# Fewer idle TensorE products at the head of an eleven-stage kernel: eleven for fourteen, and one for two behind the first condition products

## The chip, the cores and the metric

One Trainium2 chip, eight cores. Every core runs the same program on its own element of the batch; the cores exchange nothing. The metric is the device time of the slowest core in microseconds (us).

## The reference

Four transformer layers in a row on x of 8 x 128 x 128 (batch, tokens, channels), 16 heads of 8 channels, float32. Cut to what matters here:

```
# layer 0, first half; context and condition go to all four layers
mod = silu(t_emb) @ ada_w + ada_b            # shift, scale, gate vectors
xm1 = ln(x) * (1 + scale_sa) + shift_sa      # normalise, then modulate
q, k, v = split(xm1 @ qkv_w + qkv_b)         # 16 heads of 8
x = x + gate_sa * (softmax(q k^T * SCALE) v @ sa_proj_w + sa_proj_b)
# then: cross attention to 77 context rows, GELU MLP
# layer 1: attention in shifted windows of 64, attention to the top 16 of 77, gated MLP
# layer 2: rotary attention with a mask, cross attention, GELU MLP
# layer 3: attention to prototypes, three routed experts, gate; returns x + delta
```

## The kernel before, in words

Each core holds its 128 x 128 activation and all weights in on-chip memory. The layers are written out as eleven phases, one after the other; each engine has its own instruction stream in program order, and semaphores tie the streams together. Nothing reorders the work: what stands first on an engine runs first.

The head of the program, which the change touches, runs like this.

- SyncE issues the loads one after the other: FIRST (the condition vector, the biases, the identity), the two modulation weight blocks of phase 0 (`w0_ada`, L512), the q, k, v weights (`w0_qkv`, L513), and then all else. ScalarE issues the load of x.
- GpSimd clears `zero_b` (L530), one column of zeros.
- TensorE waits for `zero_b` and then multiplies zeros by zeros: `idle(n)` issues n products of a 128 x 128 zero block and 128 x 512 zeros into a bank of PSUM that nobody reads (L852). They compute nothing and wait for nothing.
- Then TensorE waits for FIRST, for `w0_ada` and for silu(condition), and makes the two condition products (L870; each is a float32 product of one column, shown as two passes in the trace), then further idle products (`IDLE["cols"]`), then the transpose of the normalised x (`transpose_xn`, L982), then two idle products (`IDLE["modulate"][0]`), and then the projections to k, q and v (L995, L1000, L1013).
- Meanwhile VectorE takes the statistics of x (L1454, L1459), GpSimd the reciprocal root (L541), VectorE the normalised XN (L1465). VectorE then reads the condition products into PRM (L1496, L1504; `read_cols`), and once the transpose is there it writes HT, the modulated and transposed activation (L1483; `modulate`), for which the projections wait.

The lines concerned:

```
IDLE = {"start": 14,
        "cols": 2,
...
            pe.wait_ge(zeros_ready, 1)
            idle(IDLE["start"])
            pe.wait_ge(loaded["first"], 16)
            for p, kind in enumerate(PHASES):
                setup(p)
                idle_bank = BQ if p in QK_AT else IDLE_BANK
                if p:
                    idle(IDLE["norm"].get(p, 0), idle_bank)
                elif kind in NORMED:
                    idle(IDLE["cols"])
```

`setup(0)` makes the condition products of phase 0; `IDLE["start"]` and `IDLE["cols"]` are used nowhere else.

Of the kernel before, what the change touches and what calls it, by code (L numbers as in the profile page):

```python
# [100 lines left out]
for _i, (_n, _l) in enumerate(ROWS):  # L101
# [5 lines left out]

IDLE = {"start": 14,  # L110
        "cols": 2,
        "norm": {3: 1, 4: 1, 6: 1, 7: 1},
        "modulate": {0: 2, 1: 3, 2: 3, 7: 0},
        "maxima": {ROPE: 2, TOP: 2},
# [33 lines left out]
def qk_chunks(p):  # L148

    return sum(n for q, n in QK_AT.values() if q == p)  # L150
# [6 lines left out]
def qk_products(p):  # L157

    return sum(n + has_query_bias(q) for at, (q, n) in QK_AT.items() if at <= p)
# [34 lines left out]
def build(nc, first, x, ctx_t, tables, rows, key_mask0, key_mask2, self_mask, w_dram, out):  # L194
# [4 lines left out]
    with ctx:  # L199
# [648 lines left out]
        def _(pe):  # L848
            def idle(n, at=IDLE_BANK):

                for _ in range(n):
                    pe.matmul(bank(at, 0, 512), zero_b[:, :].broadcast_to([P, P]),  # L852
                              zero_b[:, :].broadcast_to([P, 512]), start=True, stop=True)
# [331 lines left out]
            def open_y(p):  # L1185
                carry_x(p)
                if out_bias(p) is not None:
                    add_bias(p)
# [69 lines left out]
# [10 lines that stand above are left out]
                if p in OPENED_EARLY:  # L1268
                    carry_x(p)
                    add_bias(p)  # L1270
                if kind in NORMED:
# [5 lines left out]
                    elif p != PROTO_AT:  # L1277
                        idle(IDLE["modulate"].get(p, 1), idle_bank)
                if kind in HEADS:
# [3 lines left out]
                    if p in QK_AT:  # L1283
                        pe.wait_ge(qk_ready, qk_products(p))
                    idle(IDLE["scores"].get(p, 0), 3)
                    if not qk_chunks(p):
# [6 lines left out]
                    if kind in CTX:  # L1293
                        open_y(p)
                    idle(IDLE["maxima"].get(kind, 0), BQ)
                    if kind == TOP:
# [681 lines left out]
```

## Time and profile before

| | |
|---|---|
| three timed runs, slowest core | 112.19 us median (112.17 to 112.37) |
| the profiled execution: its time, and its span on the slowest core | 111.75 us, 110.0 us |
| spans of the eight cores | 109.1 to 110.0 us |
| TensorE busy | 93.8 us of 110.0 (85%), 747 products, 55 of them idle ones |
| VectorE, ScalarE, GpSimd busy | 72.6, 60.2, 37.7 us |

The span runs from the first to the last instruction of a core; the profiled execution's time lies 1.75 us above its longest span. The rows are from core 0, the slowest core of that execution, unless a group names another. A row of the timeline gives start and length in us, then engine, line, operation, output from inputs; a busy TensorE product's length is modelled and overlaps its neighbours, so that its rate is read from the distance of starts.

### The profile page before, as it was taken

Reading aid. Unit: us, or ns where it says so; the run is one execution under the profiler, and the core shown is the slowest. Engines: PE = TensorE matmul, PEld = TensorE weight load, DVE = VectorE, ACT = ScalarE, POOL = GpSimd, SP = SyncE. Lnnn points to the kernel's source line nnn. Section 1 sums busy time; section 2 is a strip of 40 time slices with the busy share of each in tenths; the row PEclk is TensorE's granted clock in tenths of the full one; section 3 lists DMA queues with packets and bytes.
Section 4 is the critical chain, followed back from the end, with each engine's and each line's share of the span. In section 5 each row is a group of like instructions: output and inputs, shape, how many; then the busy total and the mean of one; then the engine's idle time right before and its main releaser. Section 6 shows DMA issues by size and latency. Waiting matters only on the chain.

```text
span 110.0 us, 2166 instructions; the slowest of 8 cores (109.1 to 110.0 us)
## 1 busy us (share of the span) xinstructions
PE 93.8 (85%) x747; PEld 63.6 (58%) x747; DVE 72.6 (66%) x289; ACT 60.2 (55%) x188; POOL 37.7 (34%) x67
## 2 busy tenths in 40 slices
PE   6999788879899888999765899799689988996980
PEld 2365366357674546747533598364457656795970
DVE  6626984659353586489999658466974885553372
ACT  5604971177565795134467365655951393655760
POOL 8700796025201039503697040210994050201000
PEclk9999999999999999999999999999999999999999
DMA  4895999998300000000000000000000000000000
GB/s 88 161 261 158 305 333 329 369 310 296 140 0 6 0 0 0 0 6 0 0 3 3 0 0 0 6 0 0 0 0 6 0 3 0 0 0 0 6 0 27
DMA packets 2174, 7.74 MB, mean 70 GB/s; under 512 B 753, under 2 KB 1521, under 8 KB 1777
## 3 DMA queue, kind: packets, MB, share of 16 engines
q1 hardware_dynamic: 2016, 7.52, 22.2%
q8 instruction: 6, 0.10, 0.3%
q10 hardware_dynamic: 146, 0.07, 0.2%
q14 instruction: 6, 0.05, 0.1%
HBM read 7.53 MB, written 0.07 MB: 69 GB/s over the span
## 4 chain that ended last, share of the span: by engine, by line
PE 47%; ACT 18%; issue 13%; DVE 10%; POOL 9%; POOLq 1%; DVEq 0%; ACTq 0%
ACT E L722 9%; PE PS L852 8%; PE PS L1160 5%; ACT EC L722 5%; PE PS L1055 3%; POOL rstd L541 3%; PE PS L1135 3%; POOL taken L588 3%; PE PS L1195 3%; POOL EC L592 2%; PE PS L1212 2%; PE PS L1220 2%; PE PS L982 2%; PE PS L1204 2%; ACT HE L777 2%
## 5 line engine op out<-in xcount | busy, mean ns | idle before, releaser
L852 PE MATMUL PS<-zero_b 128*128 128x512 bf16 x55 | 18.3, 429 | 0.9 <-POOL zero_b L530 0.9
L541 POOL TENSOR_TENSOR rstd<-mean_var,minus_half 128x1 f32<-128x1 f32 x10 | 5.6, 563 | 26.1 <-DVE mean_var L1459 26.1
L722 ACT ACTIVATE E<-PS,MX 128x128 f32<-128x128 f32 (+1 forms) x44 | 11.4, 378 | 4.2 <-DVE MX L1602 3.1
L599 POOL TENSOR_TENSOR HS<-E 128x256 f32<-128x256 f32 (+1 forms) x9 | 5.7, 637 | 15.0 <-ACT E L722 15.0
L666 ACT ACT_TABLE_LOAD x8 | 10.3, 1283 | 0.1
L852 PEld LDWEIGHTS PS<-zero_b 128*128 128x128 bf16 x55 | 6.4, 125 | 6.0 <-issue 4.4
L1608 DVE TENSOR_REDUCE MX<-PS 128x4 f32<-128x308 f32 (+2 forms) x18 | 8.7, 531 | 1.7 <-PE PS L1055 0.7
L722 ACT ACTIVATE EC<-PS,MX 128x77 f32<-128x77 f32 x28 | 6.4, 367 | 4.8 <-DVE MX L1608 4.8
L671 ACT ACTIVATE X<-PS 128x128 f32<-128x128 f32 x9 | 2.5, 278 | 11.2 <-DVE stats L1457 11.2
L1465 DVE TENSOR_SCALAR XN<-X,mean_var,rstd 128x128 f32<-128x128 f32 x10 | 3.8, 384 | 7.1 <-POOL rstd L541 7.1
L1657 DVE COPY PT<-PS 128x512 f32<-128x512 f32 (+2 forms) x9 | 5.8, 653 | 1.8 <-PE PS L1116 1.7
L1457 DVE BATCH_NORM_STATS2 stats<-PS 128x6 f32<-128x128 f32 x9 | 2.7, 299 | 6.5 <-PE PS L1195 3.6
L599 POOL TENSOR_TENSOR HS<-EC 128x156 f32<-128x156 f32 x7 | 3.6, 514 | 9.7 <-ACT EC L722 9.7
L1116 PE MATMUL PS<-FIRST,EC 128*77 128x128 f32 x36 | 5.4, 279 | 1.6 <-POOL EC L592 1.2
L1116 PE MATMUL PS<-FIRST,E 128*128 128x128 f32 x30 | 5.1, 285 | 1.8 <-ACT E L722 1.8
L677 ACT ACTIVATE QT<-PS,FIRST 128x128 f32<-128x128 f32 x4 | 1.5, 368 | 9.1 <-PE PS L993 5.5
L1116 PEld LDWEIGHTS PS<-FIRST,EC 128*77 128x77 f32 x36 | 4.1, 147 | 3.2 <-DVE left_b L1634 1.7
L588 POOL TENSOR_SCALAR taken<-left_b 128x308 f32<-128x308 f32 (+1 forms) x4 | 3.5, 885 | 6.4 <-DVE left_b L1634 6.4
L1160 PE MATMUL PS<-PT,VC 77*32 77x128 f32 x96 | 4.3, 280 | 1.6 <-ACT PT L746 1.6
L739 ACT ACTIVATE E<-PS,MX 128x77 f32<-128x77 f32 x16 | 4.3, 322 | 2.1 <-DVE left_a L1622 2.1
L1116 PEld LDWEIGHTS PS<-FIRST,E 128*128 128x128 f32 x30 | 3.2, 141 | 3.8 <-ACT E L722 3.6
L746 ACT ACTIVATE PT<-PS 77x512 f32<-77x512 f32 (+2 forms) x9 | 5.2, 576 | 0.0
(253 smaller groups left out, 238.9 us busy)
## 6 DMA issues: line engine op xcount, KB each, us to landing
W<-in_w SPq DMA_DIRECT2D x1, 2052.5 KB, 22.8
W<-in_w SPq DMA_DIRECT2D x1, 1920.0 KB, 13.1
W<-in_w SPq DMA_DIRECT2D x1, 1600.0 KB, 17.2
W<-in_w SPq DMA_DIRECT2D x1, 832.0 KB, 7.5
W<-in_w SPq DMA_DIRECT2D x1, 256.0 KB, 5.7
W<-in_w SPq DMA_DIRECT2D x1, 192.0 KB, 4.1
W<-in_w SPq DMA_DIRECT2D x1, 128.0 KB, 3.5
TABLES<-in_tables SPq DMA_DIRECT2D x1, 128.0 KB, 13.0
```

Of the source, the lines that this page charges most:

```text
L541: pool.tensor_tensor(rstd[:, :], mean_var[:, 1:2], minus_half[:, :], ALU.pow).then_inc(rstd_done.sem, 1)
L588: pool.tensor_scalar(taken[:, c, 0:h1, :], left_b[:, c, 0:h1, :], 0.5 * REPLACED, None, ALU.is_le).then_inc(taken_ready.sem, 1)
L599: pool.tensor_tensor(HS[:, c, :, 0:m], exps_of(p, c, 0, m), exps_of(p, c, m, 2 * m), ALU.add).then_inc(half_sum.sem, 1)
L666: act.activation(table_probe[:, 3 + p:4 + p], table_probe[:, 0:1], func)
L722: ins = act.activation(dst[:, j, :], scores_at(p, c, j, j + 1), ACT.Exp, bias=MX[:, c, j:j + 1])
L739: ins = act.activation(E1[:, c, j, :], bank(c, j * NC, j * NC + NC), ACT.Exp, bias=MX[:, c, j:j + 1])
L746: act.activation(dst, src, ACT.Copy).then_inc(pt_ready[c].sem, 1)
L852: pe.matmul(bank(at, 0, 512), zero_b[:, :].broadcast_to([P, P]), zero_b[:, :].broadcast_to([P, 512]), start=True, stop=True)
L1116: ins = pe.transpose(bank(c, j * P, j * P + P, n), src[:, c, j, 0:n], ident)
L1160: ins = pe.matmul(PS[32 * j:32 * j + 32, BO, 0:P], values_of(vals, c, j)[0:n, :], PT[0:n, c, j, :], start=start, stop=stop, skip_group_che ...
L1608: dve.tensor_reduce(MX[:, c, :], bank(c, 0, CH * n).rearrange("p (h k) -> p h k", h=CH), AX.X, ALU.max, negate=True).then_inc(max_done.sem, 1)
L1657: dve.tensor_copy(dst, src).then_inc(pt_ready[c].sem, 1)
```

## The change

Two numbers of the table `IDLE` change, and nothing else does:

```
-IDLE = {"start": 14,
-        "cols": 2,
+IDLE = {"start": 11,
+        "cols": 1,
         "norm": {3: 1, 4: 1, 6: 1, 7: 1},
```

The head of TensorE's stream before, up to the first scores (L852 are the idle products, L870 the condition products, L982 the transpose of the normalised x, L995 to L1013 the projections):

```order
L852 MATMUL PS<-zero_b 128x512 x14
L870 MATMUL PS<-silu_cond,W 128x1 x2
L852 MATMUL PS<-zero_b 128x512 x2
L982 MATMUL PS<-FIRST,XN 128x128
L852 MATMUL PS<-zero_b 128x512 x2
L995 MATMUL PS<-HT,W 128x128
L1000 MATMUL PS<-HT,W 128x128
L1013 MATMUL PS<-W,HT 128x128
```

The same stretch now:

```order
L852 MATMUL PS<-zero_b 128x512 x11
L870 MATMUL PS<-silu_cond,W 128x1 x2
L852 MATMUL PS<-zero_b 128x512
L982 MATMUL PS<-FIRST,XN 128x128
L852 MATMUL PS<-zero_b 128x512 x2
L995 MATMUL PS<-HT,W 128x128
L1000 MATMUL PS<-HT,W 128x128
L1013 MATMUL PS<-W,HT 128x128
```

Three products are gone ahead of the condition products and one between these and the transpose. All other rows of TensorE, and all rows of the four other engines, are the same.

## Rows read from the trace of the kernel before

**Rows 1.** Spans of cores 0, 1, 5 and 6, with mean granted clock.
```profile
core 0: 110.0 us, clock 1.000
core 1: 109.7 us, clock 1.000
core 5: 109.9 us, clock 1.000
core 6: 109.1 us, clock 1.000
```

**Rows 2.** Chain that ended last, core 0, from start: start, length, piece.
```profile
0.88 5.48 PE PS L852 x14
6.36 0.34 PE PS L870 x4
6.70 0.46 PE PS L852 x2
7.15 0.12 PE PS L982
...
7.30 0.42 DVE HT L1483
...
20.08 0.65 PE PS L852 x3
```

**Rows 3.** Timeline, first condition products of cores 0, 1, 5, 6, in order.
```profile
6.20 0.50 PE L870 MATMUL PS<-silu_cond,W 128*128 128x1 f32 x4
5.95 0.50 PE L870 MATMUL PS<-silu_cond,W 128*128 128x1 f32 x4
6.21 0.50 PE L870 MATMUL PS<-silu_cond,W 128*128 128x1 f32 x4
5.41 0.50 PE L870 MATMUL PS<-silu_cond,W 128*128 128x1 f32 x4
```

**Rows 4.** Idle products, core 0, windows 0.8:3.7, 5.4:6.0, 8:100 (ns min/median/max, starts).
```profile
L852 PE MATMUL PS<-zero_b x7: 609/634/634, 0.9 to 3.4; 128*128 128x512 bf16 x7
...
L852 PE MATMUL PS<-zero_b x4: 380/380/584, 5.1 to 6.0; 128*128 128x512 bf16 x4
...
L852 PE MATMUL PS<-zero_b x37: 376/379/392, 19.9 to 95.3; 128*128 128x512 bf16 x37
```

**Rows 5.** Timeline of TensorE in core 6, the fourteen products.
```profile
0.88 4.69 PE L852 MATMUL PS<-zero_b 128*128 128x512 bf16 x14 [0.88 <-POOL zero_b L530]
```

**Rows 6.** Stretch 2 to 3 us, core 0: busy by engine, granted clock (1.00), DMA.
```profile
2.00:3.00 1.00, 1.00 (x4) 0.31 (x3) 0.91 (x2) 0.65 (x2) 1.00 (x3) 1.00 1.31 245
```

**Rows 7.** Timeline, VectorE in core 0, last row: XN in core 5.
```profile
4.77 0.70 DVE L1465 TENSOR_SCALAR XN<-X,mean_var,rstd 128x128 f32<-128x128 f32 x1 [0.74 <-POOL rstd L541]
...
6.74 0.16 DVE L1496 TENSOR_TENSOR PRM<-PS,FIRST 128x2 f32<-128x2 f32 x1 [1.26 <-PE PS L870]
6.93 0.15 DVE L1504 TENSOR_SCALAR PRM<-PRM 128x1 f32<-128x1 f32 x1
7.30 0.41 DVE L1483 TENSOR_SCALAR HT<-PS,PRM 128x128 f32<-128x128 f32 x1 [0.22 <-PE PS L982]
...
5.06 0.70 DVE L1465 TENSOR_SCALAR XN<-X,mean_var,rstd 128x128 f32<-128x128 f32 x1 [0.74 <-POOL rstd L541]
```

**Rows 8.** Issue of `w0_ada` and `w0_qkv`, and their us to landing, core 0.
```profile
1.14 0.42 SPq L512 DMA_DIRECT2D W<-in_w  x1
...
1.61 0.42 SPq L513 DMA_DIRECT2D W<-in_w  x1
...
W<-in_w SPq DMA_DIRECT2D x1, 192.0 KB, 4.1
W<-in_w SPq DMA_DIRECT2D x1, 128.0 KB, 3.5
```

**Rows 9.** Timeline of TensorE, core 0: projections k and q.
```profile
7.77 0.49 PE L995 MATMUL PS<-HT,W 128*128 128x128 f32 x2
8.09 0.39 PE L1000 MATMUL PS<-HT,W 128*128 128x128 f32 x2
```

## The prediction

> **What bounds the kernel now.** I read the spans of the cores first, then the chain that ended last, then TensorE's timeline at the head core by core, then the single durations of the idle products, and last what else the head waits for.
>
> The chain begins with the fourteen idle products: 5.48 us, then 0.34 us of condition products, 0.46 us for the two idle products behind them, 0.12 us of the transpose, and then HT on VectorE [rows 2]. No wait for a load or another engine stands between these pieces, so the head is bound by the length of TensorE's own stream, most of which computes nothing.
>
> The cores show that the head counts in full. The condition products start at 6.20, 5.95, 6.21 and 5.41 us in cores 0, 1, 5 and 6 [rows 3], and the spans are 110.0, 109.7, 109.9 and 109.1 us [rows 1]. Span less start is 103.80, 103.75, 103.69 and 103.69: a core that leaves the head 0.8 us earlier ends 0.8 us earlier or a little more. Nothing in the 104 us behind it takes that back, no load either, although the loads don't wait for TensorE.
>
> Why the heads differ is in the durations. In core 0 the seven products that start up to 3.4 us take 609 to 634 ns; of those that start from 5.1 to 6.0 us the first takes 584 and the other three 380; behind 8 us all 37 take 376 to 392 [rows 4]. The granted clock of the stretch from 2 to 3 us reads 1.00 all the same [rows 6], so that column doesn't show the low clock at the start; the spacing does. Three products in a row at the short duration add 0.65 us to the chain [rows 2], 0.217 us each, which is 512 columns at 2.4 GHz. With three such ahead of 6.20 the eleventh product ends at 6.20 - 0.65 = 5.55, so that the first eleven are (5.55 - 0.88)/11 = 0.425 us apart, 512 columns at 1.2 GHz. In core 0, then, the clock rose within the eleventh product, near its end, some 4.6 us after the first started. Core 6 starts at 0.88 us too, and its fourteen take 4.69 us instead of 5.48 [rows 5]: n products at the wide spacing, with 0.425n + 0.217(14 - n) = 5.41 - 0.88, make n = 7.2, and the rise some 3.1 us after the start. The slowest core sets the time, and cores 0 and 5 stand for it: eleven products at the wide spacing and three at the narrow one.
>
> **The change, term by term** (against the profiled execution: 111.75 us, span 110.0; the timed median is 0.44 above it, and I carry the difference over).
>
> Three products ahead of the condition products. In cores 0 and 5 the last three stand at the narrow spacing: -3 x 0.217 = -0.65 us. The condition products would then start at 6.20 - 0.65 = 5.55 us. They need `w0_ada`, which lands at 1.14 + 3.5 = 4.6 us [rows 8]: no wait.
>
> One product between condition products and transpose. TensorE gains 0.22 us here. HT also waits for PRM, though. Now the second PRM instruction ends at 6.93 + 0.15 = 7.08 and HT starts at 7.30 [rows 7], so the PRM path has 0.22 us to spare, less the step from one VectorE instruction to the next (6.90 to 6.93: 0.03). So HT gains 0.19 of the 0.22, and PRM is as late as the transpose. I take -0.18; between 0.15 and 0.22 is possible.
>
> What covers the rest. The transpose would start near 6.20 + 0.34 + 0.22 - 0.65 = 6.11 us. XN is ready at 4.77 + 0.70 = 5.47 in core 0 and at 5.76 in core 5 [rows 7]; 0.35 us of slack at least. The projections would start at 7.77 - 0.83 = 6.94 [rows 9], and `w0_qkv` lands at 1.61 + 4.1 = 5.7 [rows 8]. The early cores come closer: in core 6 all is 0.8 us earlier still, but such a core isn't the slowest.
>
> Sum: -0.65 - 0.18 = **-0.83 us**. Span 110.0 to 109.2, profiled time 111.75 to 110.9, median 112.19 to **111.36 us**.
>
> What no row prices is what the clock does when the products end just where it rises. Bounds from rows: at best it rises as before, at the same time, and the sum stands. If the runs that are timed had a later rise than the profiled one (their 0.44 us more is what two further products at the wide spacing cost, 2 x 0.21), and it stays where it was, the three removed are two at the wide and one at the narrow spacing, 1.07 us, but condition products and idle product (0.34 + 0.22) then run at the low clock and lose up to 0.56: from 0.7 to 1.2 us gained in all. That is the likeliest case's own range, 111.0 to 111.5.
>
> At worst the missing products keep the clock from rising. Every TensorE piece up to the projections then doubles: 0.34 + 0.22 + 0.12 = 0.68 more up to the transpose [rows 2]; the two idle products behind it take 0.85 and HT hides only 0.42 of them, 0.43 more; the projections of k and q, 0.71 from 7.77 to 8.09 + 0.39 = 8.48 [rows 9], 0.71 more. That is 1.82 us lost against 0.83 gained. I take the good end, as the clock had risen by the end of the eleventh product in every core of these rows.
>
> In these rows the products at the low clock are 7 in the earliest core and 11 in the latest, all in one execution. The Trainium skill, page "TensorE: Matmul & The Clock Gate", section "Part 1: The HAM clock gate", says that their number isn't the kernel's own: one kernel showed 6, 11 or 14 of them in different executions. The rows agree with the first two. By that rule a slowest core with 14 such products is to be expected in some executions; the clock then rises after the eleven have ended, and the sum is either the 0.7 to 1.2 us gained above, or the 1.0 us lost, as the rise keeps its time or is missed.
>
> **The rivals.**
>
> *Slower: the clock misses its rise.* In the slowest core the eleventh product ends before the clock has risen, and in what follows (four passes of one column, one idle product, one transpose, a wait for HT) it doesn't rise. It decides once the low clock outlasts the transpose and its idle products: 0.68 + 0.43 is then more than 0.83. Lasting through the projections, it is +1.0: **113.2 us**. For it: the rise of cores 0 and 5 is at the very end of the eleventh product, and the timed runs may rise later. Against it: no core shown rose later, and one idle product, the transpose and two more still stand behind.
>
> *Less: XN takes over.* x comes later than profiled, or the transposes wait for XN as the early cores would. XN must be 0.35 us late in the slowest core to begin to cost; at 0.8 us late it takes half of the gain: about **111.8 us**.
>
> *No change: the gain is taken back behind the head.* A wait on a load or a code fetch at a fixed time would eat it: **112.2 us**. Against it stand the spans, which follow the heads one for one over 0.8 us.
>
> **Chances.** My forecast 66%, XN 8%, taken back 6%, slower 20%, of which 2 points lie within the bound. About 0.2% (0.22 us) is what a measurement of this kernel can tell from no change. So faster 74%, within 0.2% 8%, slower 18%. The range from 111.0 to 112.4 takes in the first three cases, 80%.
>
> **What would show it.** Right: eleven L852 products, the last of them at the wide spacing in the late cores; the condition products near 5.55 us in the slowest core; transpose near 6.1; HT about 6.5, right behind the second PRM instruction; projections near 6.9; all products behind 8 us still near 380 ns; span near 109.2, and still about 103.6 us from the start of the condition products to the end. Wrong: idle products of 600 ns and more behind the condition products, or single projections taking clearly longer than the 0.49 and 0.39 us of now in any core; or the transpose waiting for XN in the slowest core; or a span less head that has grown.

## The result

The changed kernel takes 111.32 us (median of 4 executions, 111.30 to 111.45) against 112.25 us (112.17 to 112.37), a ratio of 0.9919 with a 95% interval of 0.9906 to 0.9932: 0.93 us less, where 0.83 us was forecast. The profiled execution fell less, from 111.75 to 111.33 us and from a span of 110.0 to 109.5 us. That difference is the first thing to explain, and it leads to the step that was mis-sized. One execution of an experiment below (8/1) ran at a granted clock of 0.80 to 0.92 in four cores of one die and took 119.99 us; it is left out of the ratios.

The spans of the cores in the profile after, and the first condition products of cores 0, 1, 2, 5 and 6 in that order, as in [rows 1] and [rows 3]:

```profile
core 0: 109.5 us, clock 0.996
core 1: 109.5 us, clock 0.997
core 2: 108.6 us, clock 1.000
...
core 5: 108.9 us, clock 1.000
core 6: 108.8 us, clock 1.000
```
```profile
5.55 0.83 PE L870 MATMUL PS<-silu_cond,W 128*128 128x1 f32 x4
5.55 0.85 PE L870 MATMUL PS<-silu_cond,W 128*128 128x1 f32 x4
5.00 0.50 PE L870 MATMUL PS<-silu_cond,W 128*128 128x1 f32 x4
5.26 0.50 PE L870 MATMUL PS<-silu_cond,W 128*128 128x1 f32 x4
4.98 0.50 PE L870 MATMUL PS<-silu_cond,W 128*128 128x1 f32 x4
```

Cores 2, 5 and 6 look like all cores of before, and so do 4 and 7: the condition products take 0.50 us from start to end. In cores 0 and 1 they take 0.83 and 0.85, and in core 3 0.60. In cores 0 and 1 the clock hadn't risen when the eleventh idle product ended: (5.55 - 0.88)/11 = 0.425 us apiece, all eleven at 1.2 GHz, and the condition products too, but for their very end in core 0. No core of the profile of before shows this, since fourteen products outlast the rise there. The chain of core 0, to be held against [rows 2]:

```profile
0.88 4.87 PE PS L852 x11
5.75 0.64 PE PS L870 x4
...
6.41 0.17 DVE PRM L1496
...
6.61 0.17 DVE PRM L1504
...
6.87 0.42 DVE HT L1483
...
7.33 0.49 PE PS L995 x2
```

The condition products hold the chain for 0.64 us instead of 0.34, and the chain now runs through PRM and no longer through an idle product and the transpose. TensorE's timeline of the same core shows the clock up by the single idle product (start, length): the transpose follows it 0.21 us later, and its two successors start 0.11 us behind the transpose, as before.

```profile
6.24 0.38 PE L852 MATMUL PS<-zero_b 128*128 128x512 bf16 x1
6.45 0.27 PE L982 MATMUL PS<-FIRST,XN 128*128 128x128 f32 x1
6.56 0.59 PE L852 MATMUL PS<-zero_b 128*128 128x512 bf16 x2
7.33 0.49 PE L995 MATMUL PS<-HT,W 128*128 128x128 f32 x2 [0.18 <-DVE HT L1483]
```

So in core 0 the clock rose near 6.2 us, some 5.3 us after the first product. In core 1 the idle product holds TensorE for 0.29 us, which puts the rise near 6.4. In the profile of before the latest core rose 4.6 us after the first product. Behind the head all is as it was: the 37 idle products after 8 us again take 376 to 392 ns in core 1, which answers to the last line of [rows 4].

```profile
L852 PE MATMUL PS<-zero_b x37: 376/379/392, 19.5 to 94.9; 128*128 128x512 bf16 x37
```

### The profile page after: what moved, and what is told of

It is laid out like the page before. It is cut to its first block, busy times and chain, and to the rows that moved or that the text cites. A ratio compares the mean times of both kernels' runs of the same rounds, so it can differ in the third digit from the quotient of the medians.

```text
span 109.5 us, 2158 instructions; the slowest of 8 cores (108.6 to 109.5 us)
## 1 busy us (share of the span) xinstructions
PE 93.4 (85%) x743; PEld 63.7 (58%) x743; DVE 72.4 (66%) x289; ACT 60.2 (55%) x188; POOL 37.6 (34%) x67
## 3 DMA queue, kind: packets, MB, share of 16 engines
HBM read 7.53 MB, written 0.07 MB: 69 GB/s over the span
## 4 chain that ended last, share of the span: by engine, by line
PE 46%; ACT 18%; issue 13%; DVE 11%; POOL 9%; POOLq 1%; DVEq 0%; ACTq 0%
ACT E L722 9%; PE PS L852 7%; PE PS L1160 5%; ACT EC L722 5%; PE PS L1055 3%; POOL rstd L541 3%; PE PS L1135 3%; POOL taken L588 3%; PE PS L1195 3%; POOL EC L592 2%; PE PS L1212 2%; PE PS L1220 2%; PE PS L1204 2%; PE PS L982 2%; PE PS L870 2%
## 5 line engine op out<-in xcount | busy, mean ns | idle before, releaser
L852 PE MATMUL PS<-zero_b 128*128 128x512 bf16 x51 | 17.6, 436 | 0.9 <-POOL zero_b L530 0.9
L852 PEld LDWEIGHTS PS<-zero_b 128*128 128x128 bf16 x51 | 6.2, 128 | 5.4 <-issue 3.8
```

## Experiments

All are the kernel before with other numbers in the same two places, named here by them: 14/2 is before, 11/1 the change. Each stands with its own runs of the kernel before on the same chip. Two views are weighed. *Mine*: the head's length is paid in full; the clock rises at a time that the number of products doesn't move, as long as there are enough; and the product between condition products and transpose is worth little, because PRM comes next. *The rival*: the products that are taken away delay the rise.

**11/2, only the first half.**
```
-IDLE = {"start": 14,
+IDLE = {"start": 11,
```


> Only the first half of the change: eleven products at the head, still two behind the condition products. My theory (the head is TensorE's own stream; the product between condition products and transpose is worth little, because HT then waits for the second PRM instruction): 0.10 us above the changed kernel, 111.4 us, as in the changed kernel HT starts 1.00 us after the condition products in cores 2 and 7, and 1.10 us in the kernel before. The term on record (0.18 us) gives 111.5 us. Rival (the second product behind the condition products helps the clock to rise in the late cores): not above the changed kernel, 111.3 us or less.

Measured: 111.71 us against 112.31, ratio 0.9943 (0.9922 to 0.9965), 0.6 us of the gain. By the ratios that is 0.1 to 0.3 us above 11/1, and on the other side of the rival. The median is above both of my numbers, but the interval takes in the 111.5. Its slowest core, 6, shows why (TensorE, then HT), and below it its second slowest, 7:

```profile
5.55 0.85 PE L870 MATMUL PS<-silu_cond,W 128*128 128x1 f32 x4
6.26 0.82 PE L852 MATMUL PS<-zero_b 128*128 128x512 bf16 x2
6.92 0.27 PE L982 MATMUL PS<-FIRST,XN 128*128 128x128 f32 x1
...
7.23 0.41 DVE L1483 TENSOR_SCALAR HT<-PS,PRM 128x128 f32<-128x128 f32 x1 [0.45 <-PE PS L982]
```
```profile
6.26 0.60 PE L852 MATMUL PS<-zero_b 128*128 128x512 bf16 x2
...
7.01 0.41 DVE L1483 TENSOR_SCALAR HT<-PS,PRM 128x128 f32<-128x128 f32 x1 [0.23 <-PE PS L982]
```

In core 6 the two idle products take 0.66 us (6.26 to 6.92), since the clock rises only within them, near 6.7 us, and HT starts 1.68 us behind the condition products. In core 1 of the changed kernel it is 6.89 - 5.55 = 1.34. The 0.34 us between them isn't the price of the second product alone, since the clock rose some 0.3 us earlier in that core 1. In core 7 here, where the condition products start at 5.55 us as well and the clock is up by 6.26, HT starts 1.46 us behind them: 0.12 more than 1.34. Behind eleven products the second one is worth 0.12 us in such a core, and more where the rise comes later.

**14/1, only the second half.**
```
-        "cols": 2,
+        "cols": 1,
```


> Only the second half: fourteen products at the head, one behind the condition products. My theory: 0.10 us below the kernel before, about 112.15 us; HT starts 1.00 us behind the condition products. The term on record: 0.18 us, 112.07 us. Rival (with the clock rising late in the slowest core, the removed product stood at the wide spacing there): 0.3 us or more below, 111.9 us.

Measured: 112.13 us, ratio 0.9987 (0.9971 to 1.0003). The interval, from 0.03 us more to 0.33 less, takes in no change, 0.10 and 0.18, and 0.3 just so: the time decides nothing. The trace prices it: in core 1 of this run the condition products start at 6.54 us, and HT at 7.53, 0.99 behind them; before it was 1.10 (6.20 to 7.30, [rows 3] and [rows 7]). So 0.11 us behind fourteen products, not 0.18:

```profile
7.27 0.15 DVE L1504 TENSOR_SCALAR PRM<-PRM 128x1 f32<-128x1 f32 x1
7.53 0.41 DVE L1483 TENSOR_SCALAR HT<-PS,PRM 128x128 f32<-128x128 f32 x1
```

From the end of the second PRM instruction to HT 0.11 us pass, where I had counted the 0.03 between the two PRM instructions. The run shows one thing more, in its slowest core, 5:

```profile
6.74 0.50 PE L870 MATMUL PS<-silu_cond,W 128*128 128x1 f32 x4
```

With n products 0.425 us apart and 14 - n at 0.217, n is 13.6: with fourteen products the clock can rise as late as 6.65 us. With eleven it rose near 6.4 in core 1 of 11/1 and near 6.7 in core 6 of 11/2. So nothing shows that taking three products away delays the rise.

**20/2, when does the clock rise?**
```
-IDLE = {"start": 14,
+IDLE = {"start": 20,
```


> Six products more than the kernel before at the head. Theory that the clock has risen in every core by the end of the fourteenth product: six more at 0.217 us, 1.30 us above the kernel before, 113.5 us, and the durations of the idle products show in each core at which product the clock rises. Rival (in the slowest core it rises only behind the fourteenth): some of the six stand at 0.425 us, 1.5 us or more above, 113.8 us or more, and some core shows more than fourteen products of 600 ns.

Measured: 113.44 us, ratio 1.0104 (1.0077 to 1.0131): 0.9 to 1.5 us more, which holds 1.30 and leaves little room for more than 1.5. The latest and the earliest core, 0 and 1:

```profile
7.75 0.50 PE L870 MATMUL PS<-silu_cond,W 128*128 128x1 f32 x4
6.65 0.50 PE L870 MATMUL PS<-silu_cond,W 128*128 128x1 f32 x4
```

With n products 0.425 us apart and 20 - n at 0.217, n is 12.2 and 6.9; the other six lie between. The rise comes 2.9 to 5.2 us after the first product, always within fourteen products in this execution, so that the rival for this run falls. It also shows that the 11 of the profile of before weren't the latest there are.

**8/1, three fewer than the change.**
```
-IDLE = {"start": 14,
-        "cols": 2,
+IDLE = {"start": 8,
+        "cols": 1,
```


> Three products fewer again than the changed kernel: eight at the head, one behind the condition products. Theory that the rise of the clock keeps its time, whatever TensorE does behind the products: the condition products start near 4.7 us, when their weights have landed, run at the low clock in most cores, the transpose then waits for XN, HT starts 0.3 to 0.5 us earlier than in the changed kernel: about 110.9 us. Rival (the products that are missing keep the clock from rising): the projections and first scores run at the low clock in the slowest core, 0.5 us or more above the changed kernel, 111.8 us or more.

Measured: 111.90 us, ratio 0.9972 (0.9947 to 0.9998), 0.4 to 0.6 us above 11/1. The rival holds, and my view falls at this number. Core 0, whose span is 110.0 us, while core 5 of the same execution has 108.5:

```profile
4.80 0.99 PE L870 MATMUL PS<-silu_cond,W 128*128 128x1 f32 x4 [0.33 <-issue]
...
7.09 0.65 PE L995 MATMUL PS<-HT,W 128*128 128x128 f32 x2
7.54 0.64 PE L1000 MATMUL PS<-HT,W 128*128 128x128 f32 x2
7.96 0.63 PE L1013 MATMUL PS<-W,HT 128*128 128x128 f32 x2
8.63 1.86 PE L1055 MATMUL PS<-KM,QT 32*128 32x256 f32 x10
```

Projections of 0.65 us stand where [rows 9] have 0.49 and 0.39, and the first scores take 1.86 us (1.43 in the cores whose clock has risen). The clock rises only behind 8.6 us. The products end at 0.88 + 8 x 0.425 = 4.28 us and the condition products start at 4.80, since their weights land only at 1.14 + 3.6 = 4.74. In core 5 the weights are there in time, and though all eight products stand at 0.425 us there too, the clock is up by the projections:

```profile
4.26 0.85 PE L870 MATMUL PS<-silu_cond,W 128*128 128x1 f32 x4
...
6.52 0.40 PE L995 MATMUL PS<-HT,W 128*128 128x128 f32 x2
```

That is a second rival, which none of the runs was made for: not the number of products, but the wait for `w0_ada` makes a core miss the rise. It is taken up behind the last run.

**11/1 again, 10/1, 12/1 and 11/0**, together on one chip, each with the two numbers changed as above. 11/1:

> The changed kernel once more, as the yardstick of the three others on the same chip. 0.8 to 1.0 us below the kernel before, 111.3 us. Where the clock rises late, the condition products take over 0.8 us from start to end and HT waits for the second PRM instruction; spans of the slowest core near 109.5 us.

Measured: 111.49 us against 112.27, ratio 0.9932 (0.9920 to 0.9945), the result once more. 10/1:

> One product fewer than the changed kernel at the head. Theory that the rise keeps its time down to ten products (latest rise near 6.3 us): the condition products start at 5.13 us at the low clock, HT 0.4 us earlier than in the changed kernel, 110.9 us. Rival (the rise is missed in the latest cores, as with eight products, where two cores still had the low clock at 9 us): between the 111.3 us of eleven and the 111.9 us of eight, with spans of some cores above 109.8 us and projections of 0.6 us in them.

Measured: 111.39 us, ratio 0.9936 (0.9912 to 0.9960). My 110.9 came in no execution. The median lies in the rival's range, and the single executions show why: four of seven lie at 111.12 to 111.39, three at 111.81 to 112.05, and in each of these three exactly one core has a span of 110.0 to 110.3 and all others at most 109.6. In the profiled one it is core 1 (110.1), with the clock still low at the end of the projections; core 3, whose condition products start 0.08 us earlier, has it up by then:

```profile
5.20 0.98 PE L870 MATMUL PS<-silu_cond,W 128*128 128x1 f32 x4
...
7.49 0.65 PE L995 MATMUL PS<-HT,W 128*128 128x128 f32 x2
```
```profile
5.12 0.85 PE L870 MATMUL PS<-silu_cond,W 128*128 128x1 f32 x4
...
7.10 0.49 PE L995 MATMUL PS<-HT,W 128*128 128x128 f32 x2
```

Ten products thus win another 0.1 to 0.4 us against 11/1's 111.49 when every core's clock rises, and lose 0.3 to 0.6 when one misses it. 12/1:

> One product more than the changed kernel at the head. Theory (in the slowest core the twelfth product stands at 0.425 us, but the condition products behind it run partly at the higher clock): 0.2 to 0.3 us above the changed kernel, 111.55 us. Rival (it stands at 0.217 us as the profile of before has it, and costs that in full): 0.22 us above. Third view (eleven are too few and the clock is late because of it): not above the changed kernel.

Measured: 111.67 us, ratio 0.9947 (0.9935 to 0.9959), 0.18 us above 11/1 on the same chip. Theory and rival differ by less than the two intervals, so this doesn't separate them. The third view, that eleven are too few, falls: all six executions (111.57 to 111.76) lie above all six of 11/1 (111.33 to 111.55). 11/0:

> The last product between condition products and transpose is taken out too. Theory that HT waits for PRM, not for the transpose: no change against the changed kernel, 111.3 us, within 0.1 us; HT still starts 1.00 us behind the condition products in the early cores. Rival (this product is what lets the clock rise in the late cores): 0.2 us or more above the changed kernel, with projections of 0.6 us in the late cores. The path of the transpose as bound would give 0.2 us or more below.

Measured: 111.36 us, ratio 0.9925 (0.9912 to 0.9938): no change against 11/1, as the wait for PRM has it. Core 4, where the rise is late (TensorE, then the second PRM instruction and HT):

```profile
5.55 0.85 PE L870 MATMUL PS<-silu_cond,W 128*128 128x1 f32 x4
6.26 0.45 PE L982 MATMUL PS<-FIRST,XN 128*128 128x128 f32 x1
...
6.63 0.15 DVE L1504 TENSOR_SCALAR PRM<-PRM 128x1 f32<-128x1 f32 x1
6.89 0.41 DVE L1483 TENSOR_SCALAR HT<-PS,PRM 128x128 f32<-128x128 f32 x1
```

HT starts at 6.89 us, as in core 1 of the changed kernel, though the transpose ran 0.29 us earlier. And the clock rose without this product.

**9/2 and 8/4, the condition products earlier among as many products.**

> Eleven idle products in all, as with ten and one or eleven and none, but the condition products stand two products earlier, right when their weights land (4.7 us). Theory that only what TensorE does up to about 5.5 us decides on the rise: the 0.7 us of condition products at the low clock now lie fully inside that stretch, more cores miss the rise than with ten and one (3 of 7 executions there): 111.6 us or more, single cores at 110 us. Rival (the number of idle products ahead of the transpose decides): like eleven and none or better, since PRM is then ready long before HT: 111.2 to 111.4 us.

Measured: 111.28 us, ratio 0.9920 (0.9894 to 0.9946). Five of six executions lie at 111.12 to 111.33 and one at 112.17, where one core has 110.4 us. My expectation of 111.6 was wrong, the rival's number came; the one execution keeps the doubt.

> Twelve idle products in all, as in the changed kernel, with the condition products behind the eighth. Theory (as above, what TensorE does before 5.5 us decides): the rise is missed in late cores as with eight and one, and the four products then stand at 0.425 us on the path: 112.3 us or more. Rival (the number of products decides, wherever they stand): the rise is kept, no projection takes 0.6 us, the four products cost about 0.2 us against the changed kernel, 111.6 us.

Measured: 112.48 us, ratio 1.0020 (0.9999 to 1.0041). Here my number came: in 11 of 12 executions at least one core has 110.3 us or more. The one in the profile is core 5 (110.6):

```profile
4.57 0.98 PE L870 MATMUL PS<-silu_cond,W 128*128 128x1 f32 x4
5.41 1.87 PE L852 MATMUL PS<-zero_b 128*128 128x512 bf16 x4
7.07 0.42 PE L982 MATMUL PS<-FIRST,XN 128*128 128x128 f32 x1
...
8.14 0.65 PE L995 MATMUL PS<-HT,W 128*128 128x128 f32 x2
```

Four dense products right behind the condition products don't raise this core's clock: the projection at 8.14 us still takes 0.65. So it isn't the number of products ahead of the transpose that decides; twelve in all are safe as 11/1 and not as 8/4.

The traces narrow it down further. The clock was missed in five profiled cores: 0, 2 and 4 of 8/1, 1 of 10/1 and 5 of 8/4. In all five the condition products start 0.07 to 0.52 us behind the end of the idle products at the wide spacing, and 0.06 to 0.13 us after `w0_ada` landed (its issue at 1.14 us plus its time to landing): TensorE stood waiting for it, and the clock was still low behind the wait. In sixteen profiled cores the idle products and the condition products ran at the low clock without such a gap, two of them behind eight products (8/1) and four behind nine (9/2). None of the sixteen missed the rise. The wait alone doesn't make a miss: in cores 6 and 7 of 8/1 and 6 of 8/4 it follows eight low-clock products, and yet the clock is up in the condition products (four passes in 0.44 us, where the five cores that missed took 0.84). Core 7 of 9/2, with a gap of 0.06 us, rose during the condition products. Over all profiled cores `w0_ada` lands between 3.2 and 5.1 us; eleven products at the wide spacing end at 5.55, ten at 5.13. So every miss goes with the wait, and eleven products at the wide spacing outlast the load in every profiled core. No run moved the load, so this isn't shown as the cause, and the executions without a trace can't be sorted this way.

In order of time, each against its own runs of before: 9/2 0.9920, 11/1 0.9919 and 0.9932, 11/0 0.9925, 10/1 0.9936, 11/2 0.9943, 12/1 0.9947, 8/1 0.9972, 14/1 0.9987, 8/4 1.0020, 20/2 1.0104. No version beats 11/1 beyond the intervals; 10/1 and 9/2 are a little shorter in most executions and 0.3 to 0.9 us longer in the others.

## Why the prediction held, and where it didn't

- **The head counts in full: right.** Before, span less start of the condition products was 103.7 to 103.8 us; now it is 108.6 - 5.00 = 103.60 in core 2 and 108.9 - 5.26 = 103.64 in core 5, the 103.6 that was forecast. In the slowest cores it is 109.5 - 5.55 = 103.95, because their condition products now run at the low clock. So behind the condition products, which start at 5.55 us as forecast, the signs are missed there: in core 0 the transpose is at 6.45, HT at 6.87 and the projections at 7.33 us, where 6.1, 6.5 and 6.9 were expected.
- **Three products at 0.217 us: mis-sized.** The term took the latest core of one profiled execution (11 products at the wide spacing) for the latest there is. Over the 24 further executions of the kernel before, the slowest core's span is 109.8 to 110.8 us, mostly 110.3 to 110.7. By the one-for-one rule a span of 110.45 means condition products at 6.7 us and 13 products at the wide spacing. Core 5 of 14/1 shows this directly (6.74 us, 13.6 products), and the run with 20 products 12.2. In such a core two of the three products that went stood at 0.425 us.
- **The other case of the sum took its place.** It was worked out as 1.07 us removed, less what then runs at the low clock, 0.7 to 1.2 us in all, and carried as the range and not as the forecast. That is what happened. In a late core 2 x 0.425 + 0.217 = 1.07 us went, the four passes of the condition products take 0.71 us instead of 0.36, 0.35 lost, and the product behind them gave 0.11. Added up from these rows that is -1.07 + 0.35 - 0.11 = -0.83 us. That is the forecast's number with other terms: the rise that comes later takes away more wide products, and what it costs behind them was put at nothing in the forecast. That they cancel is luck. Measured were 0.93 us in the result and 0.78 when 11/1 was run again. And this is why the profiled execution fell by 0.42 us only: its 111.75 was an early one among executions of 112.2 to 112.4.
- **One product for 0.18 us: mis-sized.** 0.11 us in a core whose clock has risen, since the step from PRM to HT is 0.11 us and not 0.03. Where the clock rises late it is 0.12 in core 7 of 11/2; of the 0.34 in its core 6 a part is the later rise itself. That PRM becomes the last thing HT waits for was right, and 11/0 shows it.
- **XN and `w0_qkv` have slack in the slowest core: right.** XN ended at 5.36 us in core 0 and the transpose started at 6.45. The slack was smaller than counted for `w0_qkv`: in core 1 of 11/2 it holds the projections until 7.19 us, 0.14 us ahead of those of core 0 here. In the early cores the cover is gone: in core 6 the projections wait for `w0_qkv` (0.25 us), whose load now stands in that core's chain in place of the idle products.

```profile
1.62 4.93 DMA W<-in_w
...
6.68 0.46 PE PS L995 x2
```

- **The clock misses its rise: didn't happen with eleven, and is real one product further.** In the 10 executions of 11/1 no core is above 109.8 us. The price, 1.82 us lost if the low clock lasts through the projections, was a bound, and the traces show less: from the condition products to the end core 1 of 10/1 takes 110.1 - 5.20 = 104.9 us and core 0 of 8/1 110.0 - 4.80 = 105.2, which is 1.3 and 1.6 above 103.6. Against a core whose clock rises late but in time the loss is 0.8 us (110.1 against 109.3 in 10/1).
- **The rule of the Trainium skill** ("TensorE: Matmul & The Clock Gate", "Part 1: The HAM clock gate"), by which the number of low-clock products at the start varies from one execution to the next: the runs agree, with 7 to 14 here, and add that the cores of one execution differ as well. It was the better guide than the one profile, and its milder branch is the case that came.
- **Not settled:** why 9/2 mostly keeps the rise and 8/4 mostly doesn't. The two differ in one product ahead of the condition products, in two behind them, and in the wait for `w0_ada`. All five misses in the traces have the wait, but no run took these apart.

## What to carry to other kernels

One profile shows one draw of when the clock rises; where a head is paid for by the slowest of eight cores, take the latest over many executions, which the list of the cores' spans gives without a trace. Warm-up products are worth taking away until the first core misses its rise; from there one product costs more in some executions than it wins in the others. Before taking more away, look when the load lands that the first real product needs: in these traces every miss had a wait for it. And when a product is removed from a path, look at what waits beside it (PRM here) with the step that a trace shows for that pair of instructions: two neighbours on one engine were 0.03 us apart here, two others 0.11.

## What the runs showed that was not expected

- The column of the granted clock read 1.00 while products stood 0.425 us apart [rows 6]. In some cores whose clock rose behind the products it reads a little less over the span (0.996 in core 0 after), in others not: core 5 of 8/4, still at the low clock at 8.14 us, has 1.000. Spacing and duration are the safer reading.
- Four passes of the one-column float32 products hold TensorE for 0.36 us at 2.4 GHz (5.00 to 5.36 in core 2 after) and for 0.71 at 1.2 (5.55 to 6.26 in core 4 of 11/0): as with 512 columns, twice as long, though hardly a column streams.
- Once missed, the rise came 2 us and more later: the clock was still low near 8.6 us in core 0 of 8/1, and at 9.01 us in core 5 of 8/4 (a projection of 0.63 us), where the latest rise that wasn't missed is near 6.7.
